# The shared FFN of batch 0 moved from the shared stage into the last batch of scans

## The edit

The shared weights get places of their own and are loaded at the start, by the SP queue. The columns of batch 0 are loaded into `xin` ahead of the last batch of scans. In that batch `early` runs gate (steps 0 to 3), silu (10), up (11 to 14), product (12 to 15) and down (25, 27) through psF, with `acc` and `tmp` as buffers; the 128x1024 result goes to DRAM and is read back into `ysh` in the routed stage. The shared stage has 7 groups, `LATE`, instead of 8, and its loops are written out. `xg` and `xrow` get other places, and the first half of the final residual is loaded without waiting for the shared stage's end. Hunks that only declare or renumber are left out.

```diff
@@ -44,6 +44,7 @@
     RS = 8
     CG = 4
+    LATE = NB - 1
     HP = P // 2
...
@@ -54,6 +55,7 @@
     xs_d = nc.dram_tensor("slot_in", (SLOT_TILES * P, DIM), F32).ap()
     bc_d = nc.dram_tensor("bc_rows", (NB, 2 * N, L), F32).ap()
+    ysh_d = nc.dram_tensor("shared_rows", (P, J, DIM), F32).ap()
...
@@ -133,22 +138,15 @@
         sb("wg_rest", [P, E * KC * FF - HALF * DIM], where=M)
         wd = sb("wd", [P, E, FC, DIM], where=M)
-        SH = ExitStack()
-        ctx.enter_context(SH)
-        shg = sb("shg", [P, KC, FF], where=SH)
-        shu = sb("shu", [P, KC, FF], where=SH)
-        shd = sb("shd", [P, FC, DIM], where=SH)
-        xg = [sb("xg0", [P, KC, L], where=SH)]
-        SH.close()
         fx0 = sb("fx0", [P, HALF, DIM], where=M)
         sg = [sb(f"sg{i}", [P, FF], where=M) for i in range(2)]
-        xg.append(sb("xg1", [P, KC, L], where=M))
         xsl = [sb(f"xsl{i}", [P, DIM], where=M) for i in range(2)]
         actS = [sb(f"actS{i}", [P, FC, L], where=MS) for i in range(2)]
+        xg = [sb(f"xg{i}", [P, KC, L], where=MS) for i in range(2)]
         MS.close()
...
@@ -178,7 +176,7 @@
         le = sb("le", [1, SLOT_TILES, E], where=R)
         exi = sb("exi", [1, SLOT_TILES], I32, where=R)
-        xrow = [sb(f"xrow{i}", [P, J, DIM], where=R) for i in range(2)]
+        xrow = [fx0[:, i * J:(i + 1) * J] for i in range(2)]
         fst = [sb(f"fst{i}", [P, 2, 6], where=R) for i in range(FRING)]
...
@@ -336,6 +344,9 @@
                         first = ((2 * h + (o if r == 0 else 1 - o)) * 2 + r) * HP
+            for dst, src in ((shg, sh_gate), (shu, sh_up), (shd, sh_down)):
+                sp.dma_start(dst[:], src.rearrange("(k p) n -> p k n", p=P)).then_inc(sh_loaded, 16)
+
             def next_x(f):
...
@@ -399,7 +410,13 @@
             for i in range(2, NB - 2):
             iteration(NB - 2, 0, False, True, True, True)
+            sp.wait_ge(h1_ready, NB)
+            sp.wait_ge(xnT_kept, 16)
+            sp.dma_start(xin[:].rearrange("p j d -> p (j d)"), xnT_d[0]).then_inc(e_loaded, 16)
             iteration(NB - 1, 1, False, False, True, True)
+            sp.wait_ge(e_kept, 2)
+            sp.dma_start(ysh_d.rearrange("p j d -> p (j d)"),
+                         tmp[:, 0:2].rearrange("p h t -> p (h t)")).then_inc(e_stored, 16)
             iteration(NB, 0, False, False, False, True)
...
@@ -434,7 +451,8 @@
                     rows = slice((h * NB // 2 + g) * J, (h * NB // 2 + g + 1) * J)
-            sp.wait_ge(s_down, 2 * NB)
+            sp.wait_ge(e_stored, 16)
+            sp.dma_start(ysh[:, 0:J, :], ysh_d).then_inc(ysh_loaded, 16)
             load_residual(fx0, 0)
...
@@ -693,6 +711,19 @@
                     act.wait_ge(xnT_ready, KC * b + k + 1)
+            def early(q):
+                if q in (1, 2, 3, 4):
+                    c = q - 1
+                    act.wait_ge(e_gate, c + 1)
+                    nc.scalar.activation(acc[:, c], psF[:], ACT.Identity).then_inc(e_gate_kept, 1)
+                if q == 10:
+                    act.wait_ge(e_gate_kept, FC)
+                    nc.scalar.activation(acc[:], acc[:], ACT.Silu).then_inc(e_silu, 1)
+                if q in (26, 28):
+                    h = q // 2 - 13
+                    act.wait_ge(e_down, h + 1)
+                    nc.scalar.activation(tmp[:, h], psF[:], ACT.Identity).then_inc(e_kept, 1)
+
             def keep_y(b, h):
...
@@ -727,6 +758,8 @@
                         front(i + 1, 1 - par, q)
                         back(i - 1, q)
+                    if not do_front:
+                        early(q)
                     if q == 10 and (do_front or do_back):
...
@@ -854,10 +887,8 @@
                 back(NB - 1, q)
-            for dst, src in ((shg, sh_gate), (shu, sh_up), (shd, sh_down)):
-                act.dma_start(dst[:], src.rearrange("(k p) n -> p k n", p=P)).then_inc(sh_loaded, 16)
             act.wait_ge(xnT_kept, 16 * (NB - 1))
-            act.dma_start(xg[0][:].rearrange("p k t -> p (k t)"), xnT_d[0]).then_inc(xg_loaded[0], 16)
+            act.dma_start(xg[0][:].rearrange("p k t -> p (k t)"), xnT_d[1]).then_inc(xg_loaded[0], 16)
             for q in range(11, Q):
...
@@ -875,33 +906,22 @@
             def sh_keep(g):
                     act.wait_ge(s_down, 2 * g + h + 1)
-                    nc.scalar.activation(ysh[:, bass.ds(g * J + 2 * h, 2), :].rearrange("p a c -> p (a c)"),
+                    first = (g + 1) * J + 2 * h
+                    nc.scalar.activation(ysh[:, first:first + 2, :].rearrange("p a c -> p (a c)"),
                                          (psF, psG)[h][:], ACT.Identity).then_inc(s_kept, 1)
-            for c in range(FC):
-                sh_silu(0, c)
-            def load_group(g, i):
-
+            def load_group(g):
                 act.wait_ge(s_up, (g - 1) * FC)
-                act.dma_start(xg[i][:].rearrange("p k t -> p (k t)"),
-                              xnT_d[bass.ds(g, 1)].rearrange("a p c -> p (a c)")).then_inc(xg_loaded[i], 16)
-
-            load_group(2, 0)
-            for c in range(FC):
-                sh_silu(1, c)
-            load_group(3, 1)
-            sh_keep(0)
-            with act.Fori(2, NB - 3, 2) as g:
-                for h in range(2):
-                    for c in range(FC):
-                        sh_silu(g + h, c)
-                    load_group(g + h + 2, h)
-                    sh_keep(g + h - 1)
-            for g in (NB - 2, NB - 1):
+                act.dma_start(xg[g % 2][:].rearrange("p k t -> p (k t)"), xnT_d[g + 1]).then_inc(xg_loaded[g % 2], 16)
+
+            for g in range(LATE):
                 for c in range(FC):
                     sh_silu(g, c)
-                sh_keep(g - 1)
-            sh_keep(NB - 1)
+                if g + 2 < LATE:
+                    load_group(g + 2)
+                if g:
+                    sh_keep(g - 1)
+            sh_keep(LATE - 1)
...
@@ -1044,6 +1064,11 @@
                     dve.wait_ge(x1_half, 2 * (b + 1))
+            def early_act(c):
+                dve.wait_ge(e_silu, 1)
+                dve.wait_ge(e_up, c + 1)
+                nc.vector.tensor_tensor(acc[:, c], psF[:], acc[:, c], ALU.mult).then_inc(e_act, 1)
+
             def choose(b):
...
@@ -1075,6 +1100,8 @@
                         scan(i, q)
                             inject(i, par, q + 1)
+                    if do_scan and not do_front and q in (12, 13, 14, 15):
+                        early_act(q - 12)
                     if do_back:
...
@@ -1386,7 +1410,9 @@
                         pe.wait_ge(ao_done, 2 * b + 1)
                         pe.wait_ge(prow_kept, b + 3)
-                    elif b > 0:
+                    elif b == NB - 2:
+                        pe.wait_ge(e_act, FC)
+                    else:
                         pe.wait_ge(xnT_copied, KC * b)
...
@@ -1401,6 +1427,8 @@
                         pe.wait_ge(xnT_copied, KC * b + 1)
                         pe.wait_ge(dt_ready, C * (b + 3))
+                    elif b == NB - 2:
+                        pe.wait_ge(e_kept, 2)
                     else:
...
@@ -1425,6 +1453,41 @@
                     pe.wait_ge(dve_bx, i * DQ + q // 2)
                                  start=True, stop=True).then_inc(b_bcast, 1)
+
+            def early(q):
+                columns = xin[:].rearrange("p j d -> p (j d)").rearrange("p (k t) -> p k t", k=KC)
+                if q in (0, 1, 2, 3, 11, 12, 13, 14):
+                    gate = q < 4
+                    c = q if gate else q - 11
+                    if q == 0:
+                        pe.wait_ge(sh_loaded, 16 * 3)
+                        pe.wait_ge(e_loaded, 16)
+                        pe.wait_ge(xnT_copied, KC * (NB - 2))
+                        pe.wait_ge(dt_ready, C * NB)
+                    elif gate:
+                        pe.wait_ge(e_gate_kept, c)
+                    elif c == 0:
+                        pe.wait_ge(e_gate_kept, FC)
+                    else:
+                        pe.wait_ge(e_act, c)
+                    w = shg if gate else shu
+                    for k in range(KC):
+                        last = nc.tensor.matmul(psF[:], w[:, k, c * P:(c + 1) * P], columns[:, k],
+                                                start=(k == 0), stop=(k == KC - 1))
+                    last.then_inc(e_gate if gate else e_up, 1)
+                if q in (25, 27):
+                    h = q // 2 - 12
+                    pe.wait_ge(e_act, FC)
+                    if h == 0:
+                        pe.wait_ge(x1_half, 2 * (NB - 1))
+                    else:
+                        pe.wait_ge(e_kept, 1)
+                    for j in (2 * h, 2 * h + 1):
+                        for c in range(FC):
+                            last = nc.tensor.matmul(psF[:, (j % 2) * DIM:(j % 2 + 1) * DIM],
+                                                    acc[:, c, j * P:(j + 1) * P], shd[:, c],
```

(50 more changed lines are left out.)

## The program it belongs to

```python
x = x + _layernorm(_L0_attn_ref(_layernorm(x), ...))
# in _L0_attn_ref, per step t; D_INNER = 512, D_STATE = 16
state = exp(A * dt_t) * state + B_t * x_t
y = einsum('bnd,bd->bn', state, C_t) + D * x_t
out = silu(y) @ out_proj_w.T + shortcut

x = x + _layernorm(_L0_ffn_ref(_layernorm(x), ...))
# in _L0_ffn_ref; H = 256, I = 512, E = 8
score = sigmoid(max(x @ gate_w)); top_id = argmax(x @ gate_w)
routed = the expert top_id of (x * score)        # silu(g) * u @ rt_down
shared = silu(x @ sh_gate) * (x @ sh_up) @ sh_down
return shared + routed
```

## The kernel as it stood

| what | us |
|---|---|
| time, median of 3 runs (lowest to highest) | 1524.09 (1523.89 to 1526.13) |
| profiled execution, its time / its span | 1533.3 / 1531.4 |
| busy in the span: PE / DVE / ACT / POOL | 1204.2 / 1020.5 / 799.8 / 1014.7 |
| last batch of scans | about 898 to 1008 |
| tail of the last batch | about 1008 to 1048.7 |
| shared stage, its matmuls on the chain | 1048.7 to 1218.6 |
| last scatter issued by GpSimd | 1136.6 |
| transfer xr<-in_x, issue to landing, median | 5.8 |

### One profiled run, no edit

One profiled execution on the slowest core, in us unless ns is written; L12 is line 12 of the kernel. 1 busy time (PEld: TensorE's weight loads), 2 busy tenths in 40 slices (PEclk: granted clock), 3 DMA queues, 4 the chain that ended last, 5 costly groups with the idle time before them and its releaser, 6 DMA issues.

```text
span 1531.4 us, 15602 instructions
## 1 busy us (share of the span) xinstructions
PE 1204.2 (79%) x4766; PEld 526.9 (34%) x4767; DVE 1020.5 (67%) x1059; ACT 799.8 (52%) x1386; POOL 1014.7 (66%) x476
## 2 busy tenths in 40 slices
PE   4774877869769878878887877757999999999920
PEld 2221223224224223223222322233655655665510
DVE  4698998998898998998998997924111022232245
ACT  6666667668658667668667664533111111111135
POOL 0599999999999999999999999931450000000043
PEclk9897899899899899899899898877999999999965
DMA  2802301401321220230230230027730111111144
GB/s 60 312 0 76 119 0 57 157 22 57 104 76 46 94 97 23 89 124 2 96 125 2 97 124 1 28 82 262 287 131 14 46 54 41 41 41 48 34 139 146
DMA packets 77953, 128.46 MB, mean 84 GB/s; under 512 B 7616, under 2 KB 56384, under 8 KB 73792
## 3 DMA queue, kind: packets, MB, share of 16 engines
q1 hardware_dynamic: 67120, 108.93, 20.6%
q10 hardware_dynamic: 7696, 10.36, 1.9%
q0 software_dynamic: 3072, 8.39, 1.7%
HBM read 95.94 MB, written 31.72 MB: 83 GB/s over the span
## 4 chain that ended last, share of the span: by engine, by line
POOL 36%; PE 34%; issue 13%; DVE 9%; ACT 7%; DMA 1%; another core or an unknown queue 0%; ACTq 0%; POOLq 0%; DVEq 0%
POOL state L495 22%; POOL bx L484 12%; PE psX L1543 10%; PE psX L1490 7%; DVE state L1067 4%; PE bank L1560 2%; PE psY L1560 2%; PE psY L1512 2%; PE bank L1512 2%; PE bank L1393 2%; PE psY L1434 1%; POOL lt L500 1%; DVE acc L1007 1%; ACT psX L711 1%; PE bank L1426 1%
## 5 line engine op out<-in xcount | busy, mean ns | idle before, releaser
L495 POOL TENSOR_TENSOR state<-state,cbc 128x1024 f32<-128x1024 f32 x256 | 606.4, 2391 | 12.5 <-DVE state L1067 12.4
L1067 DVE TENSOR_TENSOR_SCAN state<-psX,bx 128x1024 f32<-128x1024 f32 x256 | 578.0, 2278 | 42.9 <-ACT psX L711 23.9
L711 ACT ACTIVATE psX<-dt,aneg 128x511 f32<-128x511 f32 x512 | 330.6, 679 | 216.5 <-DVE state L1067 215.4
L484 POOL TENSOR_TENSOR bx<-xh,bbc 128x1024 f32<-128x1024 f32 x128 | 309.7, 2420 | 59.0 <-DMA bbc<-bc_rows 42.5
L1434 PE MATMUL psY<-state,ident 64*64 64x512 f32 x2048 | 303.2, 683 | 51.5 <-POOL state L495 51.3
L561 POOL DMA_INDIRECT fy<-slot_out,slot x32 | 31.9, 998 | 346.8 <-DMA slot_out<-yo 334.0
L1426 PE MATMUL bank<-prow,ident 128*128 128x512 f32 x256 | 170.2, 752 | 104.4 <-DVE bx L1055 104.2
L1055 DVE TENSOR_TENSOR bx<-xh,bank 128x1024 f32<-128x1024 f32 x128 | 152.9, 1194 | 0.5 <-PE bank L1426 0.5
L1434 PEld LDWEIGHTS psY<-state,ident 64*64 64x64 f32 x2048 | 64.8, 144 | 247.8 <-issue 123.7
L1221 DVE TENSOR_TENSOR actN<-sg,psX 128x512 f32<-128x512 f32 x39 | 26.8, 687 | 144.9 <-ACT sg L910 144.9
L1426 PEld LDWEIGHTS bank<-prow,ident 128*128 128x128 f32 x256 | 47.3, 220 | 202.2 <-DVE bx L1055 160.8
(11 more groups left out here) (183 smaller groups left out, 1529.1 us busy)
## 6 DMA issues: line engine op xcount, KB each, us to landing
cbc<-bc_rows SPq DMA_DIRECT2D x32, 1024.0 KB, 5.1
bbc<-bc_rows SPq DMA_DIRECT2D x16, 1024.0 KB, 6.0
slot_in<-ao SPq DMA_DIRECT2D x1, 4992.0 KB, 27.3
xsl<-slot_in SPq DMA_DIRECT2D x39, 128.0 KB, 2.2
slot_out<-yo ACTq DMA_DIRECT2D x39, 128.0 KB, 2.4
xin<-in_x SPq DMA_DIRECT2D x8, 512.0 KB, 4.2
xr<-in_x SPq DMA_DIRECT2D x8, 512.0 KB, 5.8
x_rows<-ao SPq DMA_DIRECT2D x8, 512.0 KB, 2.9
```

Of the source, the lines that this page charges most:

```text
L484: nc.gpsimd.tensor_tensor(bx[q % RB][:], xh[par][:, h * CH:(h + 1) * CH], bbc[:, n // 2].unsqueeze(1).broadcast_to([P, CH, L]), ALU.mult). ...
L495: nc.gpsimd.tensor_tensor(w[:], w[:], cbc[:, n].unsqueeze(1).broadcast_to([P, CH, L]), ALU.mult).then_inc(weighted, 1)
L711: e = nc.scalar.activation(decay[q % RD][:, c, 1:L], dt[par][:, h * CH + c, 1:L], ACT.Exp, scale=aneg[:, h * CH + c, n:n + 1])
L1067: nc.vector.tensor_tensor_scan(st[q % RS][:].rearrange("p c t -> p (c t)"), decay[q % RD].rearrange("p c t -> p (c t)"), bx[q % RB][:].rea ...
```

## Measured

Change in run time: -1.8%.

The changed kernel took 1497.94 us (1495.65 to 1500.25, 4 runs) against 1525.07 us before (1523.89 to 1526.13, 4 runs): a ratio of 0.9822, 95% interval 0.9804 to 0.9841, or 27.1 us less. One group of the shared FFN accounts for 20.6 us of that. The profiled execution took 1497.41 us, its span 1495.6 us.

The account below looks back on a forecast made before the run. The prediction took GpSimd to bound the last batch of scans and TensorE the shared stage. From 1524.1 us it took off 20.6 for one group and added about 1, giving 1504.5 us, range 1501 to 1511.

Parts of the forecast that it names:

- The missing group: Shared stage behind the scans: one of eight groups leaves the TensorE-bound chain, saving 20.6 us from 1524.1 us.
- I allow 0 to 3 us, likeliest 1: Last batch of scans: cost allowed for the moved group's matmuls waiting on one bank and meeting the output projection.
- TensorE would come to 100 of 110 us: Last batch of scans: TensorE's busy 79.5 us plus the group's 20.6 us, still below GpSimd.
- half a megabyte more in front costs 0 to 1 us: Last residual load: the early rows' store goes ahead of it, with 3.7 us spare, costing 0 to 1 us.
- finds them ready: Routed stage: starting 20 us earlier, its weights and scattered rows are there, the last scatter issuing some 80 us ahead.
- The way to the other side: Last batch of scans: TensorE delays B's broadcasts and VectorE's scans, GpSimd waits over 24 us: 1528 us; chance of slower 0.02.

## Looking back

### Why the prediction was wrong

The main cause of the measured 27.1 us is the one forecast: a group of 20.63 us is gone from a stage that TensorE alone sets, and its copy in the last batch of scans costs nothing. The stage went from 169.9 to 149.3 us. But the forecast of 1504.5 us (1501 to 1511) was 6.6 us too high, and the measured 1497.94 us lie outside its range. The step that failed is the beginning of the routed stage: the change also drops a wait ahead of a bulk load there, and the prediction put this at nothing. It was worth 2.4 to 4.4 us. The 1 us allowed for the early group was not needed either, and 1.7 us in the routed stage that the prediction had no term for are not explained.

1. *The missing group, "1524.1 - 20.6"*: right to 0.1 us. The other seven groups kept their 20.6 us each.

2. *"I allow 0 to 3 us, likeliest 1"* for the early group in the scans: it was 0, the lower end. The batch takes 111.6 us with it and 111.5 us without. With the group left out the whole kernel took 1499.17 us, against 1497.94 with it. That TensorE would come to 100 of 110 us was wrong: it came to 90.69 in that window, or 88.9 in the batch itself. The 20.6 us were added to a busy time of 79.50 us that had been taken at a granted clock of 0.83 on average (the two levels, 1.2 and 2.4 GHz, mixed); with the group inside it was 0.93, and TensorE's other matmuls ran faster for it. In the same batch without the group the matmuls that sum the states took 45.5 us, and with it 36.2. The Trainium skill, "TensorE: Matmul & The Clock Gate", section "What's actually happening", says that activity releases the throttle; by that rule, the trace agrees, with 0.81 against 1.00 in the 14 us of the up matmuls, without and with the group.

3. *"half a megabyte more in front costs 0 to 1 us"* at the last residual load: it cost 0. The load landed after 5.1 us instead of 4.4, well ahead of its use, and the tail took 41.0 us in both.

4. *The routed stage "finds them ready"*, weights and scattered rows: right, but this was where the sum broke off. The prediction took it that the routed stage begins as before, only 20 us earlier, as soon as the shared stage ends. The diff also drops a wait of the queue that loads: before, the 2 MB of the final residual were issued at that very boundary, ahead of the third slot tile. The tile was asked for 2.5 us behind the boundary instead of 0.4, and such tiles took 6.0 us to land instead of 2.0; TensorE stood for 3.17 us (2.67 in a second trace of the kernel before) and then ran at 1.2 GHz for some matmuls. With the wait put back into the changed kernel, and all else of it kept, the entry to the routed stage took 16.45 us instead of 11.54, and the kernel 1503.82 us. With that load alone moved away in the kernel before, the kernel took 1520.54 us instead of 1523.83, and the entry 11.52 us. Writing the loops out moved nothing (1523.96). So this term was worth 2.4 and 4.4 us by the entries in two traces of the kernel before, 4.9 us with the wait put back and 3.3 us by the medians, and it stood in the profile of before: the wait of 3.17 us and the clock of 0.50 behind it were in the chain and the windows, and the loads of the residual in the timeline at 1218.63.

5. What is left: 1.7 us in the routed stage (229.8 us against 231.5). It is there in all three kernels that are built on the change (229.8 changed, 229.8 with the wait put back, 229.6 without the early group), and not in the kernel before with the residual moved (231.5), so neither the boundary loads nor the early group make it; with the loops of before written out it was 231.0. It is spread over the whole stage: a pair of slot tiles takes 12.26 us in the kernel before and 12.17 in the changed one. Which part of the change does it is open. Another 2.0 us lie in the start and the scans, where the traces of unchanged parts differ by as much (the first weighted state at 55.5 to 57.4 us over seven traces): no part of the change is shown to give them.

The sum with what was measured is 1525.1 - 20.6 - 2.4 to 4.4 (entry) - 1.7 = 1498.4 to 1500.4 us, with 1497.94 measured.

The way to the other side, that GpSimd waits over 24 us in the last batch because broadcasts of B come late, did not begin: GpSimd was busy for all of the 111.61 us there.

### What to carry to other kernels

Work that goes into a stage set by another engine can be free as long as that engine's own supply stays ahead, as it was here. Its time at the full clock, added onto a busy time that was taken at a lower one, gives too much: here 100 us instead of 90.69. Where a diff drops or moves a wait, look up what the waiting queue issues right behind it and what else lies in that queue: a bulk load at a stage boundary can delay the small loads that the next stage lives on, here by some 4 us each. An "issue" gap on TensorE just behind a boundary, followed by matmuls at half clock, is worth opening in the timeline of the queue that loads.

### What the runs showed of the hardware

- More work on TensorE raised its clock. In the 14 us in which the early group's up matmuls run the granted clock was 0.81 without the group and 1.00 with it, and 25.0 us of early matmuls (9.7 + 7.9 + 7.4) raised TensorE's busy time in the last batch of scans only from 81.2 to 88.9 us, at a granted clock of 0.82 and 0.94.
- A gap of 2.65 to 4.0 us without a matmul was followed by matmuls at 1.2 GHz: eight of them took 5.66 us behind a gap of 3.17 us and 5.33 behind one of 4.00, 4.25 us where the gap was 2.65 us, and 3.69 us without a gap. The page "TensorE: Matmul & The Clock Gate" of the Trainium skill warns in "Loop structure matters more than you think" of loops in which TensorE idles for a DMA and drops to half clock; the trace agrees, with 0.50 of the full clock behind a single wait of 3.17 us for one 128 KB load.
- Loads of 128 KB issued behind 2 MB took 6.0 us to land (5.4 in a second trace), and 2.0 us on nearly idle DMA engines. The Trainium skill, "DMA: Bandwidth & Descriptors", "Issuing engines are not separate DMA queues", says that the transfers of all issuers interleave on the same 16 engines; no run here shows it, as one queue issued all of these loads, and whether another one would have helped was not tried.
